# A pairwise-product network: four mixed buffers, transposes three steps apart, and the layers of each pass inside the next pass

### What does this kernel compute?

```python
e = stack([tbl_f[ids[:, f]] for f in range(32)], axis=1)     # 1024 x 32 x 64, gathered rows
p, q = e[:, rows, :], e[:, cols, :]                          # the 496 pairs of fields
pij = einsum('bpe,dpe,bpd->bp', p, kernel, q)                # kernel: 64 x 496 x 64
h = concatenate([pij @ W.T + b, dense_ctx], axis=1)          # 1024 x (256 + 16)
h = maximum(h @ W_top1 + b_top1, 0)                          # 512 wide
h = maximum(h @ W_top2 + b_top2, 0)                          # 256 wide
y = h @ W_top3                                               # 1024 x 1
```

### Which lines change?

It has three parts. There are four mixed buffers instead of two, and a copy is placed four steps behind the mixed step that frees its buffer. The places of the transposes, from the second pass on, are at least three steps apart. And the three layers of passes 0 to 2 become eight jobs each (the transposed row products, four pieces of layer 1, two of layer 2, one of layer 3), placed from step 10 of the next pass on, at least two steps away from other jobs; each writes one half of `tp`, 256 columns wide, and ScalarE empties it with the activation. Only the last pass has its layers behind the loop, in the banks of `t_ps`; there the selector-summed quarters 0 and 1 of layer 1 are multiplied ahead of the wait for the rest. `h1`, `h2` and `y` get tiles of their own, and `pij` is kept for two passes.

```diff
-PIJ_PLACE = 10
+MIX_BUFS = 4
+MIX_AFTER = 4
+JOB_GAP = 3
+TOWER_PLACE = 10
...
+TOWER_JOBS = [("pij", 0), *(("layer1", m) for m in range(H1 // P)), *(("layer2", m) for m in range(H2 // P)),
+              ("layer3", 0)]
+
+
 def jobs():
+
 
 
     first = {}
@@ -208,31 +215,39 @@
     places, nxt = {}, NSTEPS
     for b in reversed(range(NBLOCKS)):
         lead = LEAD if b >= BLOCKS else FIRST_LEAD if b >= LATE_BLOCKS else 0
-        place = min(first[b] - lead, nxt)
+        place = min(first[b] - lead, nxt - (JOB_GAP if b >= BLOCKS else 0))
         if b >= BLOCKS:
             place = min(place, (b - 3) * SPP // BLOCKS)
         places[b] = nxt = max(place, 0)
-    order = [(places[b], 0, b) for b in range(NBLOCKS)]
-    order += [((p + 1) * SPP + PIJ_PLACE, 1, p) for p in range(PASSES - 1)]
-    order.sort()
-    order.append((NSTEPS, 1, PASSES - 1))
-    at = {}
-    for j, (s, kind, n) in enumerate(order):
-        at.setdefault(s, []).append(j)
-    return [(kind, n) for _, kind, n in order], at
+    order = [(places[b], ("x", b, 0)) for b in range(NBLOCKS)]
+    taken = set(places.values())
+    for p in range(PASSES - 1):
+        at = (p + 1) * SPP + TOWER_PLACE
+        for layer, m in TOWER_JOBS:
+            while taken & {at - 1, at, at + 1}:
+                at += 1
+            taken.add(at)
+            order.append((at, (layer, p, m)))
+    order.sort(key=lambda job: job[0])
+    order.append((NSTEPS, ("pij", PASSES - 1, 0)))
+    steps = {}
+    for j, (s, _) in enumerate(order):
+        steps.setdefault(s, []).append(j)
+    return [job for _, job in order], steps
 
 
 JOBS, JOBS_AT = jobs()
-JOB_OF_BLOCK = {n: j for j, (kind, n) in enumerate(JOBS) if kind == 0}
-JOB_OF_PIJ = {n: j for j, (kind, n) in enumerate(JOBS) if kind == 1}
+JOB_OF_BLOCK = {n: j for j, (kind, n, _) in enumerate(JOBS) if kind == "x"}
+JOB_OF = {job: j for j, job in enumerate(JOBS) if job[0] != "x"}
 
 MIXED_STEPS = [p * SPP + i for p in range(PASSES) for i, s in enumerate(PASS_STEPS) if s.kind == "mixed"]
 MIX_AT = {}
 for _i, _s in enumerate(MIXED_STEPS):
     _b = _i // (BLOCKS // 2) * BLOCKS + 2 * (_i % (BLOCKS // 2)) + 1
     _placed = next(s for s, js in JOBS_AT.items() if JOB_OF_BLOCK[_b] in js)
-    MIX_AT.setdefault(max(_s - MIX_LEAD, MIXED_STEPS[_i - 2] + 1 if _i >= 2 else 0, _placed), []).append(_i)
-    assert max(_s - MIX_LEAD, _placed) <= _s and (_i < 2 or MIXED_STEPS[_i - 2] < _s)
+    _free = MIXED_STEPS[_i - MIX_BUFS] + MIX_AFTER if _i >= MIX_BUFS else 0
+    assert max(_free, _placed) <= _s
+    MIX_AT.setdefault(max(_s - MIX_LEAD, _free, _placed), []).append(_i)
...
-        mixed = [sb(f"mixed{i}", [P, 2, ROWS]) for i in range(2)]
-        pij_sb = sb("pij", [P, QUARTERS, BATCH])
+        mixed = [sb(f"mixed{i}", [P, 2, ROWS]) for i in range(MIX_BUFS)]
+        pij_sb = sb("pij", [P, 2, QUARTERS - 1, ROWS])
+        pij_dense = sb("pij_dense", [P, BATCH])
+        h1_sb = sb("h1", [P, H1 // P, ROWS])
+        h2_sb = sb("h2", [P, H2 // P, ROWS])
+        y_sb = sb("y", [1, BATCH])
...
-            def transpose(j):
-                kind, n = JOBS[j]
-                if kind == 0:
-                    src, arrived, count = source(n)
-                    pe.wait_ge(arrived, count)
-                else:
-                    src = row_pij[n % 2].rearrange("p t k h f -> p t (k h f)")
-                    pe.wait_ge(act_reduced, (n + 1) * len(ROW_STEPS))
-                    pe.wait_ge(dve_reduced, (n + 1) * len(ROW_STEPS))
+            def layer1(dst, p, m, quarters):
+                for c in quarters:
+                    mm = pe.matmul(dst, w_eff[:, c, P * m:P * (m + 1)], pij_of(p, c),
+                                   start=(c == 0), stop=(c == SUM_QUARTERS - 1))
+                return mm
+
+            def layer2(dst, m):
+                for c in range(H1 // P):
+                    mm = pe.matmul(dst, w2_sb[:, c, P * m:P * (m + 1)], h1_sb[:, c, :],
+                                   start=(c == 0), stop=(c == H1 // P - 1))
+                return mm
+
+            def layer3(dst):
+                for c in range(H2 // P):
+                    mm = pe.matmul(dst, w3_sb[:, c:c + 1], h2_sb[:, c, :], start=(c == 0), stop=(c == H2 // P - 1))
+                return mm
+
+            def do_job(j):
+                kind, n, m = JOBS[j]
                 if j:
                     pe.wait_ge(x_ready, j)
-                for t in range(BT):
-                    at = j % WIDE * ROWS + t * P
-                    mm = pe.transpose(tp[:, at:at + P], src[:, t, :], ident[:])
+                at = j % WIDE * ROWS
+                if kind in ("x", "pij"):
+                    if kind == "x":
+                        src, arrived, count = source(n)
+                        pe.wait_ge(arrived, count)
+                    else:
+                        src = row_pij[n % 2].rearrange("p t k h f -> p t (k h f)")
+                        pe.wait_ge(act_reduced, (n + 1) * len(ROW_STEPS))
+                        pe.wait_ge(dve_reduced, (n + 1) * len(ROW_STEPS))
+                    for t in range(BT):
+                        mm = pe.transpose(tp[:, at + t * P:at + (t + 1) * P], src[:, t, :], ident[:])
+                elif kind == "layer1":
+                    if n == 0 and m == 0:
+                        pe.wait_ge(tower_in, 16 * (3 + 8))
+                    pe.wait_ge(pij_ready, (n + 1) * SUM_QUARTERS)
+                    pe.wait_ge(pij_rest, n + 1)
+                    mm = layer1(tp[:, at:at + ROWS], n, m, (0, 1, 3, 2))
+                elif kind == "layer2":
+                    mm = layer2(tp[:, at:at + ROWS], m)
+                else:
+                    mm = layer3(tp[0:1, at:at + ROWS])
                 mm.then_inc(transposed, 1)
...
-            count = [0]
-
-            def layer_bank(terms):
-                n = count[0]
-                count[0] += 1
-                if n >= len(banks):
-                    pe.wait_ge(act_done, n - len(banks) + 1)
-                for k, (w, x) in enumerate(terms):
-                    mm = pe.matmul(banks[n % len(banks)], w, x, start=(k == 0), stop=(k == len(terms) - 1))
-                mm.then_inc(mm_done, 1)
-
-            def first_layer(p, m):
-                layer_bank([(w_eff[:, c, P * m:P * (m + 1)], pij_sb[:, c, HALF * p:HALF * (p + 1)])
-                            for c in range(QUARTERS)])
-
-            pe.wait_ge(tower_in, 16 * (3 + 8))
-            pe.wait_ge(pij_ready, (PASSES - 1) * SUM_QUARTERS)
-            pe.wait_ge(pij_rest, PASSES - 1)
-            pe.wait_ge(x_ready, JOB_OF_PIJ[PASSES - 2] + 1)
+            p = PASSES - 1
             pe.wait_ge(prod_ready, NSTEPS)
             sum_over_e(NGROUPS - 1)
-            for m in range(4):
-                first_layer(0, m)
-                if m == 1:
-                    transpose(JOB_OF_PIJ[PASSES - 1])
-            pe.wait_ge(x_ready, JOB_OF_PIJ[PASSES - 1] + 1)
+            do_job(JOB_OF["pij", p, 0])
+            for m in range(H1 // P):
+                layer1(banks[m][:, 0:ROWS], p, m, (0, 1))
+            pe.wait_ge(x_ready, JOB_OF["pij", p, 0] + 1)
             pe.wait_ge(pij_ready, PASSES * SUM_QUARTERS)
             pe.wait_ge(pij_rest, PASSES)
-            for m in range(4):
-                first_layer(1, m)
-            for p in range(HALVES):
-                pe.wait_ge(act_done, 4 * p + 4)
-                for m in range(2):
-                    layer_bank([(w2_sb[:, c, P * m:P * (m + 1)], h1_sb[p][:, c, :]) for c in range(4)])
-            for c in range(2):
-                pe.wait_ge(act_done, HALVES * (4 + 2) - 1 + c)
-                for p in range(HALVES):
-                    mm = pe.matmul(banks[p][32 * p:32 * p + 1, :], w3_sb[:, c:c + 1], h2_sb[p][:, c, :],
-                                   start=(c == 0), stop=(c == 1))
-            mm.then_inc(mm_done, 1)
+            for m in range(H1 // P):
+                layer1(banks[m][:, 0:ROWS], p, m, (3, 2)).then_inc(mm_done, 1)
+            pe.wait_ge(act_done, H1 // P)
+            for m in range(H2 // P):
+                layer2(banks[4 + m][:, 0:ROWS], m).then_inc(mm_done, 1)
+            pe.wait_ge(act_done, H1 // P + H2 // P)
+            layer3(banks[0][0:1, 0:ROWS]).then_inc(mm_done, 1)
...
+            def relu(dst, src, bias):
+                return nc.scalar.activation(dst, src, ACT.Relu, bias=bias)
+
             def evacuate(j):
-                kind, n = JOBS[j]
+                kind, n, m = JOBS[j]
                 act.wait_ge(transposed, j + 1)
-                at = j % WIDE * ROWS
-                if kind == 0:
+                src = tp[:, j % WIDE * ROWS:(j % WIDE + 1) * ROWS]
+                if kind == "x":
                     if n // BLOCKS >= XT_PASSES:
                         act.wait_ge(prod_ready, (n // BLOCKS - XT_PASSES + 1) * SPP)
-                    dst = xt[:, xt_at(n):xt_at(n) + ROWS]
+                    done = copy(xt[:, xt_at(n):xt_at(n) + ROWS], src)
+                elif kind == "pij":
```

(74 more changed lines are left out.)

### Where does the old version spend its time?

How to read it: one execution, slowest core, us unless ns; L and a number is a source line. 1 busy time by engine, 2 the same in 40 slices (tenths; PEclk the granted TensorE clock), 3 DMA queues, 4 the chain that set the end, 5 groups by cost and what they waited for, 6 DMA issues and landing times.

```text
span 466.1 us, 9561 instructions
## 1 busy us (share of the span) xinstructions
PE 421.9 (91%) x3472; PEld 242.3 (52%) x3472; DVE 321.1 (69%) x344; ACT 248.4 (53%) x1486; POOL 242.5 (52%) x260
## 2 busy tenths in 40 slices
PE   3664999999879999999699999996999999999997
PEld 1342565665445565565254656563546566654442
DVE  0032899889839799989387999894688998990000
ACT  1432766447647664556655764475475644662112
POOL 5777777777777777772667777714761000000000
PEclk9965999999979999999799999998899999999999
DMA  8623354211111111110111111100110000000000
GB/s 287 189 70 82 110 162 118 52 27 27 28 27 27 30 26 27 29 27 13 20 27 25 27 30 27 25 11 13 27 23 10 2 1 1 3 0 1 0 0 0
DMA packets 13584, 19.04 MB, mean 41 GB/s; under 512 B 6209, under 2 KB 6849, under 8 KB 13538
## 3 DMA queue, kind: packets, MB, share of 16 engines
q0 software_dynamic: 8192, 8.40, 9.2%
q1 hardware_dynamic: 5346, 10.04, 6.7%
HBM read 18.42 MB, written 0.00 MB: 40 GB/s over the span
## 4 chain that ended last, share of the span: by engine, by line
PE 72%; ACT 7%; issue 7%; POOL 6%; DVE 6%; DMA 1%; ACTq 0%; DVEq 0%
PE t_ps L433 31%; PE acc L452 18%; PE t_ps L427 9%; PE t_ps L479 9%; PE tp L397 4%; ACT rprod L604 4%; POOL nat L374 3%; POOL gathered L374 3%; DVE prod L538 3%; DVE rprod L548 3%; ACT mixed L580 2%; ACT xt L580 1%; DMA gathered<-tbl_dram,idx 1%; DVE row_pij L559 1%; DMA idx<-ids_dram 1%
## 5 line engine op out<-in xcount | busy, mean ns | idle before, releaser
L538 DVE TENSOR_TENSOR prod<-t_ps,xt 128x1024 f32<-128x1024 f32 (+1 forms) x176 | 202.3, 1168 | 89.4 <-PE t_ps L433 89.2
L374 POOL DMA_INDIRECT gathered<-tbl_dram,idx x192 | 181.6, 946 | 86.7 <-issue 57.3
L433 PE MATMUL t_ps<-xt,kw 64*128 64x256 f32 x1472 | 199.5, 401 | 4.6 <-ACT xt L580 2.3
L604 ACT ACTIVATE rprod<-rprod 128x64 f32<-128x64 f32 x640 | 153.7, 242 | 82.4 <-DVE rprod L548 82.4
L433 PEld LDWEIGHTS t_ps<-xt,kw 64*128 64x128 f32 x1472 | 137.8, 191 | 69.2 <-issue 41.0
L604 ACT ACTIVATION_READ_ACCUMULATOR rprod<-rprod 128x1 f32 x640 | 120.0, 188 | 0.0
L452 PE MATMUL acc<-prod,sel 128*32 128x256 f32 x1472 | 93.9, 392 | 0.5 <-DVE prod L538 0.5
L548 DVE TENSOR_TENSOR rprod<-t_ps,nat 128x1024 f32<-128x1024 f32 x64 | 78.0, 1218 | 7.0 <-PE t_ps L427 7.0
L374 POOL DMA_INDIRECT nat<-tbl_dram,idx x64 | 60.7, 948 | 22.3 <-issue 19.2
L427 PE MATMUL t_ps<-kw,xt 64*128 64x512 f32 x256 | 69.2, 617 | 0.4 <-DVE prod L538 0.2
L452 PEld LDWEIGHTS acc<-prod,sel 128*32 128x32 f32 x1472 | 43.0, 112 | 43.7 <-issue 14.5
(11 more groups left out here) (23 smaller groups left out, 55.9 us busy)
## 6 DMA issues: line engine op xcount, KB each, us to landing
kw<-kraw_dram SPq DMA_DIRECT2D x15, 512.0 KB, 4.2
gathered<-tbl_dram,idx POOLq DMA_INDIRECT x192
nat<-tbl_dram,idx POOLq DMA_INDIRECT x64, 2.4
prod<-w_pair_dram SPq DMA_DIRECT2D x1, 512.0 KB, 4.2
prod<-w_dram SPq DMA_DIRECT2D x1, 512.0 KB, 4.8
w_sb<-w_dram SPq DMA_DIRECT2D x1, 512.0 KB
kw<-kraw_dram SPq DMA_DIRECT2D x1, 256.0 KB
idx<-ids_dram SPq DMA_DIRECT2D x1, 128.0 KB, 2.5
```

The lines of the kernel that those rows point to most:

```text
L374: pool.indirect_dma_start(out=dst[:, t, DIM * half:DIM * (half + 1)], out_offset=None, in_=tables[f], in_offset=bass.IndirectOffsetOnAxis( ...
L433: mm = pe.matmul(t_ps[:, s % TBUFS, h, i * ROWS:(i + 1) * ROWS], kw[DIM * h:DIM * (h + 1), step.col + i, :], xt[DIM * h:DIM * (h + 1), at: ...
L538: nc.vector.tensor_tensor(prod[:, a % PSLOTS, :, 0:n], t_ps[:, s % TBUFS, :, 0:n], x, ALU.mult)\
L604: last = nc.scalar.activation(own, own, ACT.Copy, accum_out=row_pij[p % 2][:, t, ROW_BLOCKS.index(n), h, f:f + 1])
```

### How long did it take before?

| | |
|---|---|
| time, median of 3 runs | 468.43 us (468.27 to 469.77) |
| profiled execution: time, span | 467.92 us, 466.1 us |
| PE busy, share of the span | 421.9 us, 91% |
| DVE busy | 321.1 us, 69% |
| ACT busy | 248.4 us, 53% |
| POOL busy | 242.5 us, 52% |
| mean granted TensorE clock | 0.956 of full speed |

### What happened to the run time?

The kernel now needs 3.3% less time.

The change makes the kernel faster: 452.74 us (451.99 to 453.73, four runs) against 468.35 us (466.44 to 469.77, four runs) for the kernel before. The ratio is 0.9671, with a 95% interval of 0.9631 to 0.971. The profiled execution has a span of 450.2 us and a mean granted clock of 0.977.

A forecast was written before the change was run, and what follows sets the result against it. The prediction took TensorE to set the time between the start and the layers. Its terms summed as 468.4 - 13 - 6 + 2 + 1.6 + 2 + 2 = 457 us, with a range of 449 to 465 us.

The forecast's parts named there:

- TensorE bounds the passes and idles at their heads: Between start and layers TensorE is nearly always busy; at pass heads it waits for ScalarE, 16.3 us in nine waits.
- the three long waits: ScalarE's three waits for a mixed buffer VectorE has still to read, 11.2 us in all, should go with four buffers.
- 13 us of waits: At the heads of passes, most of TensorE's 16.3 us waiting for ScalarE should go with four buffers: 13 us won.
- 6 us of clock: After each of the three long waits the lower granted clock costs an estimated 2 us; 6 us in all won.
- Moving the layers is neutral: About 31 us of layer work goes into the passes, where TensorE is full too: neither won nor lost.
- 2 us for more weight loads: In the moved layers, pieces half as wide need more weight loads per column: 2 us added.
- 1.6 us for the third layer: The moved third layer loses its two-at-a-time form: 1.6 us added.
- 2 us of hand-overs behind the last pass: Behind the last pass, nothing runs beside the chain of layers and ScalarE to hide its hand-overs: 2 us added.
- 2 us of waits for a full bank: A layer job can find the bank still full while a 2.4 us row reduction holds ScalarE: 2 us allowed.
- The strongest way to the other side: At some 24 added jobs through one bank, TensorE waits about 1.2 us each; clock falls, 478 us; slower's chance 0.07.

### Why was the prediction right in its direction and range, and wrong about the part that does it?

The prediction was 457 us in a range of 449 to 465; the change measured 452.74 us against 468.35. The main cause of the gain is the new placing of the transposes, three steps apart. It alone, put on the kernel before, gave 444.97 us, 23.8 us less than the 468.75 us of the kernel before beside it. The changed kernel without it took 473.24 us. The moved layers gave 8 us of that back, and the four mixed buffers added nothing once the transposes were apart: 444.78 us with them and 444.97 us without, and in the changed kernel 452.74 us with them and 452.22 us without. The prediction gave the spacing no term of its own. It credited the gain to the buffers, so that 457 us came near the measured time is in part luck.

- **TensorE bounds the passes and idles at their heads, waiting for ScalarE to empty the transposing bank.** Right. From 60 us to the end of the loop TensorE was idle 19.2 us before and 2.7 us after.
- **With four buffers the three long waits go.** This step failed. With the four buffers alone the kernel took 460.92 us; ScalarE no longer waited for a mixed buffer, but TensorE still waited 12.2 us at the bank, where it had been 16.3 us. With the spacing alone ScalarE still waited 7.0 us for mixed buffers, and TensorE waited 0.6 us at the bank. The old placing put three transposes into one step at the head of a pass. Each needs the one before emptied at once, and ScalarE works in order: whatever stood ahead, two mixed copies of 2.85 us or a row reduction of 2.4 us, became idle time of TensorE. Three steps apart, the same ScalarE work fits between two transposes. The same line also puts some of them up to eight steps earlier, and no run has that without the spreading; but 13.5 of the 16.3 us were waits of the second and third transpose of one step. The prediction saw ScalarE's wait for a buffer beside TensorE's wait in the list of totals and took it for the cause. In order of time the kernel before speaks against that: TensorE's waits of 3.94 us ended at 129.99, 226.38 and 323.88 us, and ScalarE's waits of 3.74 us ended 11 to 12 us later, at 140.71, 238.20 and 334.93 us, while TensorE was busy.
- **13 us of waits and 6 us of clock are won.** Both too small. With the spacing alone TensorE's idle time from 60 us to the end of the loop fell from 19.2 to 3.1 us, by 16.1 us. The busy time of the same instructions fell from 340.6 to 332.7 us, by 8.0 us, and the granted clock of the stretch rose from 0.97 to 1.00. Behind one wait of before it was 0.50 for 5 us, and 32 summing matmuls took 3.64 us in place of 1.94.
- **Moving the layers is neutral but for 7.6 us of additions** (2 us for more weight loads, 1.6 us for the third layer, 2 us of hand-overs behind the last pass, 2 us of waits for a full bank). The sum came close: 8.0 us, both between 444.78 and 452.74 us with the other two parts in place and between 468.75 and 476.76 us without them. Its parts hold only in part. The third layer took 0.95 us in a pass and 1.04 us at the end, against 0.46 us when two ran at a time, some 2 us in all. Behind the last pass TensorE waited twice for ScalarE, 0.6 us each. The waits for a full bank were 0.5 us, and half-width matmuls cost nothing in a row: at the end 32 of them took 6.92 us, 0.216 us each, where 96 of twice the width took 41.4 us, 0.431 us each. Most of the cost lies within the passes. With four buffers and the spacing in both kernels, one pass took 102.0 us with the seven layer pieces of the pass before in it and 88.8 us without, so 13.1 us for work that had been a quarter of 43.2 us, or 10.8 us. If the other two passes are alike, three make 6.9 us. The end shrank from 46.3 us to 15.2 us, by 31.1 us instead of the 32.4 us of three quarters, which makes 1.3 us more. Part of the 2.3 us per pass is in the trace: a layer-1 piece took 1.93 us from its first matmul to the next step's, against 1.73 us for the same eight instructions in the row at the end, and the third layer 0.95 us against 0.46 us. That gives 0.2 us at six entries and 0.5 us once, 1.7 us; the other 0.6 us per pass is open.
- **The strongest way to the other side**, new waits of 1.2 us at every added job and 478 us, did not come. In the loop after 60 us TensorE waited 1.1 us for ScalarE in all, and 0.6 us of that was no wait at the bank. The spacing of the jobs from each other and from the transposes is in the same code as the moved layers, so even the layers alone, 476.76 us, had no such waits besides those of before.

One layer-1 piece within a pass of the changed kernel, on TensorE (start, duration, line, tiles, instructions). It starts at 158.28 us and the next step's matmuls at 160.21 us, 1.93 us later:

```profile
158.28 1.56 PE L406 MATMUL tp<-pij,w_eff 128*128 128x256 f32 x6
159.68 0.59 PE L406 MATMUL tp<-pij_dense,w_eff 128*128 128x256 f32 x2
160.21 2.00 PE L481 MATMUL t_ps<-xt,kw 64*128 64x256 f32 x16
```

The Trainium skill, on the page Perfetto Trace Analysis (Optimization Strategy), says that where the most-contended engine changes over time, performance may be improved by interleaving those stretches. Here it does not change: VectorE rests in the layers, but TensorE is the full engine there and in the passes, and interleaving the two cost 8.0 us. The same page (Matmuls) advises to rotate independent matmul groups through different PSUM banks so that the emptying of one overlaps the next. The kernel's transposes share one bank of two halves and wait for every earlier one to be emptied; no run here gave them another bank, and spacing them brought the wait down to 0.6 us.

### What carries over to other kernels?

When a producer waits for an in-order engine to empty its buffer, look first at how close together the producer's requests are, and only then at what the engine was doing: here one line that put the requests three steps apart, and some of them earlier, was worth 23.8 us, while taking one load out of the engine's way was worth 7.8 us, and nothing once the requests were spread. Two waits that stand side by side in a list of totals are cause and effect only if they also meet in time: look at the start times before pricing a change by them. Moving work of the engine that is already full into its own busy stretch wins nothing beyond the gaps it meets, and each piece pays at its seams; compare the length of a pass with and without it. A change of several parts should be timed part by part: this one was a gain of 24 us, a part worth nothing beside it and a loss of 8 us.

### What did the runs show of the hardware?

Short idle times of TensorE cost more than their length. After 3.94 us and 0.57 us of idle time in a stretch that had run at a granted clock of 1.00, the clock was 0.50, that is 1.2 GHz, for the next 5 us although TensorE was busy 93% of them; it was 0.83 in the 5 us behind that and 1.00 again after. A wait of 2.58 us, with four buffers alone, was followed by 0.77 from 223 to 228 us and 0.89 to 233 us. A single wait of 0.92 us at 250 us, in the kernel before, left the clock at 1.00. With waits of 0.6 us or less, in the kernel with the spacing alone, it stayed at 1.00. By the Trainium skill, page TensorE: Matmul & The Clock Gate (What's actually happening), the gate grants either half or full rate and nothing between; the 0.50 of this stretch agrees, and 0.83 is then a mean over a stretch with both.
